# Router spread, groups and down products of the expert stage rearranged in a ViT tower

### Which function is being tuned?

```python
h = tokenizer(x)                                   # patches -> 64 images x 49 tokens x 128
h = h + attention(layernorm(h))                    # 8 heads of 64
x = layernorm(h)
probs = softmax(x @ Wg)                            # 8 experts
top_p, _ = top_k(probs, 2); top_p = top_p / sum(top_p)
for i in range(2):                                 # every expert runs on both weighted inputs
    w_in = x * top_p[..., i:i + 1]
    g = gelu(einsum('btd,edf->ebtf', w_in, W1) + b1)      # 8 x 512 = 32 chunks of 128 rows
    out = out + einsum('ebtf,efd->btd', g, W2) + b2_sum
h = h + out
```

### What was edited?

The router spreads only the gap of the two logits; r and 1 / (1 + r) are made from the spread rows on ScalarE, and the input is multiplied by 1 / (1 + r) on GpSimd before the experts. In the expert stage one VectorE product by r makes the second branch, from one PSUM bank into the next. The stage goes in 7 groups of 448 tokens. After the first group every odd chunk has a split down product; its Gelus are two instructions, VectorE adds and rounds it, and GpSimd makes the low part.

```diff
-    weights_sum, weights_first, weights_second, weights_diag x2   (DVE, per group)
-    spread(g, 0), spread(g, 1)                                    (PE, per group)
-    keep_scales x2, router_ratio, keep_input                      (ACT, per group)
+    def gap_diagonal(dve, g):
+        nc.vector.tensor_tensor(gap_diag[:, :, :], gap[:, :].unsqueeze(2).broadcast_to([QT, 4, QT]), ident..., ALU.mult)
+    def keep_ratio(act, g, bank):
+        nc.scalar.activation(ratios[:, g * T:g * T + T], psum[:, bank, 0:T], ACT.Exp)
+    def first_weight(act, g):
+        nc.scalar.activation(first[:, :], ratios[:, g * T:g * T + T], ACT.Ln, bias=ones[:, 0:1])
+        nc.scalar.activation(first[:, :], first[:, :], ACT.Exp, scale=-1.0)
+    def weighted_input(pool, g):
+        nc.gpsimd.tensor_tensor(normed[:, g * T:g * T + T], ffn_x[:, g % 2, :], first[:, :], ALU.mult)
...
+            FT = 448
+            FG = TOKENS // FT
+            def in_parts(n):
+                return n >= FC and n % 2 == 1
+            def bank(n):
+                return 2 * (n % PAIRS_OF_BANKS)          # PAIRS_OF_BANKS = 3
...
             def up(n):                                   # PE; three passes as before
+                    before = n - PAIRS_OF_BANKS
+                    if before >= 0:
+                        if in_parts(before):
+                            pe.wait_ge(whole_done, parts_up_to(before))
+                        else:
+                            pe.wait_ge(gelu_done, before + 1)
...
+                def second(n):                           # DVE
+                    dve.wait_ge(up_done, n + 1)
+                    nc.vector.tensor_tensor(psum[:, bank(n) + 1, 0:FT], psum[:, bank(n), 0:FT], ratios[:, tokens(n // FC)], ALU.mult).then_inc(second_done, 1)
+                def add_in_parts(n):
+                    b = parts_up_to(n) - 1
+                    dve.wait_ge(gelu_done, n + 1)
+                    nc.vector.tensor_tensor(whole[:, b % 2, :], psum[:, bank(n) + 1, 0:FT], half[:, b % 2, :], ALU.add).then_inc(whole_done, 1)
+                    dve.wait_ge(whole_done, b + 1)
+                    nc.vector.tensor_copy(hidden_hi[:, b % HALVES, :], whole[:, b % 2, :]).then_inc(hidden_hi_done, 1)
...
+                for n in range(CHUNKS):                  # DVE's order
+                    last_group(n)
+                    g, c = divmod(n, FC)
+                    second(n)
+                    if g == 0 and c % 2 == 0:
+                        low_w2(c // 2)
+                    if in_parts(n - 1):
+                        add_in_parts(n - 1)
+                    if c == FC // 2 and g + 1 < FG:
+                        split(g + 1)
+                    if c == LEAD + 1 and g:
+                        finish(g - 1)
...
+                def gelu(n):                             # ACT
+                    act.wait_ge(second_done, n + 1)
+                    if in_parts(n):
+                        nc.scalar.activation(half[:, b % 2, :], psum[:, bank(n), 0:FT], ACT.Gelu, bias=bias)
+                        here = psum[:, bank(n) + 1, 0:FT]
+                        nc.scalar.activation(here, here, ACT.Gelu, bias=bias).then_inc(gelu_done, 1)
+                        return
+                    nc.scalar.activation(act_out[:, a % 3, :, :], psum[:, bank(n):bank(n) + 2, 0:FT], ACT.Gelu, bias=bias).then_inc(gelu_done, 1)
...
+                for n in range(CHUNKS):                  # POOL
+                    if in_parts(n - 1):
+                        low(n - 1)                       # hidden_lo = whole - hidden_hi
+                    if not in_parts(n):
+                        add(n)
```

More of the change, by code:

```diff
@@ L99, in vit_tower @@
         rstd3 = square3
-        ffn_x = sb("ffn_x", [128, T])
+        ffn_x = sb("ffn_x", [128, 2, T])
+        first = sb("first", [128, T])
+        centred = sb("centred", [128, T])
         two = ctx.enter_context(ExitStack())
@@ L322, in weights_diag, with router_top @@
-            def weights_diag(dve, g, i):
-                dve.wait_ge(small_done, 4 * g + 4)
-                nc.vector.tensor_tensor(weight_diag[:, 4 * i:4 * i + 4, :], weight[:, i, :].unsqueeze(2).broadcast_to([QT, 4, QT]),
-                                        ident[0:QT, 0:QT].unsqueeze(1).broadcast_to([QT, 4, QT]), ALU.mult).then_inc(diag_done, 1)
[L327 to L332, removed]
+            def router_top(dve, g, bank):
+                for t in range(4):
+                    done = nc.vector.max(out=top[:, t, :], in_=psum[0:QT, bank, 8 * t:8 * t + 8])
+                done.then_inc(top_done, 1)
+                dve.wait_ge(top_done, g + 1)
+                if g:
+                    dve.wait_ge(diag_done, g)
+                nc.vector.tensor_tensor(gap[:, :], top[:, :, 1], top[:, :, 0], ALU.subtract).then_inc(small_done, 1)
@@ new lines, in first_weight @@
+            def first_weight(act, g):
+                act.wait_ge(ratios_done, g + 1)
+                if g:
+                    act.wait_ge(ffn_in_done, g)
+                nc.scalar.activation(first[:, :], ratios[:, g * T:g * T + T], ACT.Ln, bias=ones[:, 0:1]).then_inc(first_log, 1)
+                act.wait_ge(first_log, g + 1)
+                nc.scalar.activation(first[:, :], first[:, :], ACT.Exp, scale=-1.0).then_inc(first_done, 1)
+            def weighted_input(pool, g):
+                pool.wait_ge(first_done, g + 1)
+                nc.gpsimd.tensor_tensor(normed[:, g * T:g * T + T], ffn_x[:, g % 2, :], first[:, :], ALU.mult).then_inc(ffn_in_done, 1)
@@ L693, in norm_ffn @@
                     dve.wait_ge(rstd3_done, g + 1)
[L694 to L703, removed]
+                    if g >= 2:
+                        dve.wait_ge(ffn_in_done, g - 1)
+                    nc.vector.tensor_tensor(ffn_x[:, g % 2, :], psum[:, X1, 0:T], rstd3[:, :], ALU.mult).then_inc(ffn_x_done, 1)
                 def slot(g, j, odd):
-                    weigh_last = j == 0 and exists(g - 3)
-                    if weigh_last:
-                        weights_sum(dve, g - 3)
                     if exists(before(g, j, 3)):
@@ L726, in slot @@
                         rope(g, j, Q, COS)
[L727 to L730, removed]
+                    if j == 0 and exists(g - 3):
+                        gap_diagonal(dve, g - 3)
                     if j == 1 and exists(g + 1):
@@ L823, in slot @@
                         rope_sum(g, j, K)
+                    if j == 2 and exists(g - 3):
+                        weighted_input(pool, g - 3)
                 split_w1(0)
@@ L1067, in slot_tail @@
                     if j == 0 and exists(g - 3):
-                        spread(g - 3, 0)
+                        spread(g - 3)
                     if j == 1 and exists(g - 2):
@@ L1153, in vit_tower, with parts_up_to, sums_up_to, groups_in @@
             result_done = sem("result_done")
-            stored = sem("stored")
+            stored = [sem(f"stored{i}") for i in range(2)]
             SUM = (6, 7)
[L1157 to L1160, removed]
-            def in_parts(c):
-                return c % SPLIT_EVERY == SPLIT_EVERY - 1
-            def part_count(g, c):
-                return FC // SPLIT_EVERY * g + c // SPLIT_EVERY
+            TAIL = 7
+            CENTRE_AT, VAR_AT, LOGITS_AT, SPREAD_AT = 2, 5, 12, 18
+            CHUNKS = FC * FG
+            def in_parts(n):
+                return n >= FC and n % 2 == 1
+            def parts_up_to(n):
+                return sum(in_parts(m) for m in range(n + 1))
+            def sums_up_to(n):
+                return n + 1 - parts_up_to(n)
+            def bank(n):
+                return 2 * (n % PAIRS_OF_BANKS)
+            def groups_in(g):
+                return -(-(g + 1) * FT // T)
+            def tokens(g):
+                return slice(g * FT, g * FT + FT)
             block = own.enter_context(nc.Block())
@@ new lines, in up, with down @@
+                    pe.matmul(to, w1_lo[:, ws], f_hi[:, g % 2, :], start=False, stop=True).then_inc(up_done, 1)
+                def down(n):
+                    g, c = divmod(n, FC)
+                    if c == 0 and g >= 2:
+                        pe.wait_ge(result_done, g - 1)
+                    to = psum[:, SUM[g % 2], 0:FT]
+                    if in_parts(n):
+                        if g == 1:
+                            pe.wait_ge(w2_lo_done, c // 2 + 1)
+                        b = parts_up_to(n) - 1
+                        pe.wait_ge(hidden_lo_done, b + 1)
+                        pe.matmul(to, w2_hi[:, c // 2, :], hidden_hi[:, b % HALVES, :], start=False, stop=False)
+                        pe.matmul(to, w2_hi[:, c // 2, :], hidden_lo[:, b % HALVES, :], start=False, stop=False)
+                        pe.matmul(to, w2_lo[:, c // 2, :], hidden_hi[:, b % HALVES, :], start=False, stop=(c == FC - 1)).then_inc(down_done, 1)
@@ L1201, in down @@
                         return
-                    pe.wait_ge(hidden_done, FC * g + c + 1)
```

(166 more changed lines are left out.)

283 lines of the change are left out of this document (103 added, 180 removed).

### Where does the old version spend its time?

How to read it: one execution, slowest core, us unless ns; L and a number is a source line. 1 busy time by engine, 2 the same in 40 slices (tenths; PEclk the granted TensorE clock), 3 DMA queues, 4 the chain that set the end, 5 groups by cost and what they waited for, 6 DMA issues and landing times.

```text
span 633.6 us, 16756 instructions
## 1 busy us (share of the span) xinstructions
PE 584.9 (92%) x5894; PEld 451.9 (71%) x5967; DVE 494.8 (78%) x776; ACT 434.1 (69%) x688; POOL 460.6 (73%) x443
## 2 busy tenths in 40 slices
PE   2779999899999999999888899999999999999997
PEld 1445657778787777776666687878878787887885
DVE  4214356677878778786589999999999999999995
ACT  0136547556656466565588888888888888887885
POOL 0036077787867667686065998989989898998996
PEclk9979999799989989898989999999999999999999
DMA  8968661111111112121210000000000000000000
GB/s 197 227 179 220 186 163 66 63 64 70 66 54 66 55 63 69 54 73 35 81 54 1 2 14 1 14 1 1 13 0 13 0 0 13 0 13 0 14 1 13
DMA packets 19833, 35.09 MB, mean 55 GB/s; under 512 B 3372, under 2 KB 13220, under 8 KB 19772
## 3 DMA queue, kind: packets, MB, share of 16 engines
q1 hardware_dynamic: 19052, 32.92, 17.8%
q10 hardware_dynamic: 720, 1.32, 0.8%
HBM read 19.78 MB, written 1.61 MB: 34 GB/s over the span
## 4 chain that ended last, share of the span: by engine, by line
PE 31%; issue 8%; DVE 6%; ACT 3%; POOL 2%; DMA 1%; POOLq 0%; DVEq 0%; ACTq 0%
PE psum L1205 12%; PE psum L1184 5%; PE psum L1186 5%; PE psum L1185 5%; DVE scaled L1270 4%; POOL hidden L1419 2%; PE psum L1198 2%; DVE hidden_lo L1286 2%; ACT act_out L1355 1%; PE psum L1200 1%; PE psum L1199 1%; DMA w_sb<-in_w 1%; ACT L1355 0%; DVE f_hi L1261 0%; DVE weight_diag L324 0%
## 5 line engine op out<-in xcount | busy, mean ns | idle before, releaser
L1419 POOL TENSOR_TENSOR hidden<-act_out 128x392 f32<-128x392 f32 x256 | 276.2, 1097 | 51.0 <-ACT act_out L1355 44.9
L1355 ACT ACTIVATE act_out<-scaled,vec 128x784 f32<-128x784 f32 x256 | 237.6, 946 | 46.2 <-DVE scaled L1270 22.4
L1270 DVE TENSOR_TENSOR scaled<-psum,scales 128x784 f32<-128x784 f32 x256 | 243.5, 969 | 13.8 <-PE psum L1186 8.3
L1205 PE MATMUL psum<-hidden,w_sb 128*128 128x392 f32 x384 | 157.9, 494 | 0.0
L1184 PE MATMUL psum<-f_hi,w_hi 128*128 (+1 forms) x256 | 144.6, 565 | 1.9 <-DVE f_lo L1263 1.3
L792 POOL TENSOR_TENSOR early<-early,swapped 128x392 f32<-128x392 f32 x64 | 68.8, 1076 | 41.1 <-DMA swapped<-early 40.3
L1186 PE MATMUL psum<-f_hi,w_lo 128*128 (+1 forms) x256 | 87.4, 341 | 0.0
L1185 PE MATMUL psum<-f_lo,w_hi 128*128 (+1 forms) x256 | 87.3, 341 | 0.0
L655 DVE TENSOR_TENSOR early<-psum,const 128x392 f32<-128x392 f32 x128 | 68.1, 558 | 20.5 <-PE psum L891 13.3
L1205 PEld LDWEIGHTS psum<-hidden,w_sb 128*128 128x128 f32 x384 | 70.9, 190 | 0.8
L1184 PEld LDWEIGHTS psum<-f_hi,w_hi 128*128 128x128 f32 x256 | 48.4, 189 | 30.2 <-DVE f_lo L1263 2.0
(11 more groups left out here) (163 smaller groups left out, 1203.8 us busy)
## 6 DMA issues: line engine op xcount, KB each, us to landing
swapped<-early SPq DMA_DIRECT2D x128, 98.0 KB, 2.0
patch<-in_patches SPq DMA_DIRECT2D x32, 367.5 KB, 4.8
scales<-in_w SPq DMA_DIRECT2D x8, 256.0 KB, 5.2
w_sb<-in_w SPq DMA_DIRECT2D x8, 256.0 KB, 4.4
early<-in_inner_w SPq DMA_DIRECT2D x3, 600.0 KB, 8.0
out<-result SPq DMA_DIRECT2D x8, 196.0 KB, 1.9
scales<-in_w_qkv ACTq DMA_DIRECT2D x1, 768.0 KB, 9.4
wo_sb<-in_w_out ACTq DMA_DIRECT2D x1, 256.0 KB, 8.8
```

The source lines that it names most:

```text
L1205: pe.matmul(to, w2_sb[:, c, :], hidden[:, c % HIDDEN, :], start=(c == 0), stop=False).then_inc(down_done, 1)
L1270: nc.vector.tensor_tensor(scaled[:, c % DEPTH, :].rearrange("p (i t) -> p i t", i=2), psum[:, c % DEPTH, 0:T].unsqueeze(1).broadcast_to([1 ...
L1355: nc.scalar.activation(act_out[:, c % DEPTH, :], scaled[:, c % DEPTH, :], ACT.Gelu, bias=vec[:, V_B1 + c:V_B1 + c + 1]).then_inc(gelu_done, 1)
L1419: nc.gpsimd.tensor_tensor(hidden[:, c % HIDDEN, :], act_out[:, c % DEPTH, 0:T], act_out[:, c % DEPTH, T:2 * T], ALU.add).then_inc(hidden_d ...
```

### What were the times without the change?

| | |
|---|---|
| median of 3 runs | 627.05 us |
| the profiled execution's own time, its span | 635.62 us, 633.6 us |
| busy: PE, DVE, ACT, POOL | 92%, 78%, 69%, 73% |
| first, last up product begins | 312.3 us, 624.1 us |
| 340 to 370 us, busy: PE, DVE, ACT, POOL | 26.58, 28.77, 25.43, 22.81 us |
| 400 to 600 us, busy: PE, DVE, ACT, POOL | 198.10, 190.91, 170.28, 182.88 us |
| granted clock, 400 to 600 us | 1.00 |
| chain that ended last, largest lines | L1205 12%, L1184 5%, L1186 5%, L1185 5% |

### What was expected?

The prediction took a VectorE-ScalarE loop to bound the expert stage, which grows 20 us from 321 to 341 us; the attention stage loses about 5 us. The sum, +15 us, led to a forecast of 641 us, range 622 to 656.

### What happened to the run time?

The kernel now needs 3.8% more time.

The changed kernel takes 653.12 us (median of 4 runs) where the kernel before takes 628.37 us beside it: ratio 1.038, 95% interval 1.032 to 1.044. The profiled executions are 653.24 us, span 651.4 us, and 635.62 us, span 633.6 us.

The account below looks back on a forecast made before the run.

Parts of the forecast that it names:

- main reason: Expert stage: a closed loop of VectorE and ScalarE, 2.95 us a pair, takes over as limit from TensorE's 2.58 us.
- TensorE's work gets smaller: Expert stage: TensorE needs about 1.29 us a chunk, 289 us for 224 chunks against about 300, gaining some 10 us.
- The loop in groups two to seven: VectorE's second products, sum and copy with ScalarE's two Gelus: 2.95 us a pair of chunks, 283 us for 96 pairs.
- The splits of the input: Expert stage, VectorE: six splits stand in the same order and add up to 1.5 us each, 8 us in all.
- The first group: Expert stage: no split down products, so 32 x 1.36 us and a start, 47 us.
- The tail: End of the expert stage: 3 us.
- The attention part: Attention stage: loses one spread product and several small VectorE steps a group, about 5 us less.
- The counter-case: Expert stage: Gelu half 0.54 us, no hand-overs, loop 2.65 us, kernel 615 us; faster by over 1% had chance 0.15.

### Why was the prediction right?

The forecast was 641 us, 622 to 656, slower with a chance of 0.72; measured were 653.12 us and a ratio of 1.038. The direction and its main reason held; the time was 12 us short, and the terms of the sum were off in both directions.

In the traces the expert stage took 349.6 us, where the forecast had 341: the first group was 17 us longer than forecast, the six later groups 14 us shorter, the tail 6 us longer. The stage began 10.5 us sooner, where the forecast had 5. So the traces differ by 17.8 us, close to the forecast's 15; a good part of that closeness is luck, as large errors cancel. The timed runs differ by 24.8 us, and the traces do not explain the 7 us in between. Added to the 627.05 us of the kernel before, the forecast's 15 us also give 642 us, not 641.

The main cause of the measured slowdown is the order of work on VectorE. It stood in closed loops with ScalarE, in the first group and in the later six, so that neither engine nor TensorE could run at its own pace: in the later groups a pair of chunks took 2.79 us, where TensorE needed 2.57. With only the rounded copy moved behind VectorE's next second product (the product by r that makes the second branch), the kernel fell from a ratio of 1.038 to 0.999 (632.99 us); with the low parts of the second weights made two chunks later as well, to 0.978 (619.77 us). No instruction was taken out in either.

**TensorE's work gets smaller, and that is not what counts.** The forecast was 2.58 us a pair of chunks; 2.57 us was measured once the copy had been moved. The saving was real and unused: the changed kernel ran at 2.79 us a pair. With all down products plain, which gives TensorE more to do (2.70 us a pair), the kernel took a ratio of 1.005, less than the changed kernel's 1.038.

**The loop in groups two to seven.** The forecast was: second product, two Gelus, sum, copy, next second product, 2.95 us a pair. The steps were the right ones. It was 2.79 us, mostly because the two Gelus of 0.63 and 0.60 us took 1.13 us together, not 1.24, and the next product started 0.31 us after the copy's start, not 0.38. In the Trainium skill, "ScalarE: Activation LUTs", section "What ACT_TABLE_LOAD costs", back-to-back activations overlap by about 93 ns; the 0.10 us here agrees. Over 96 pairs the term was 15 us too large.

**The splits of the input stand in the same order.** Each group's input is split into a high and a low part on VectorE. The forecast had up to 1.5 us each, 8 us for six. The subtraction took 1.44 us and the rounding 0.39 us, 1.83 us together, and one of the six falls into the first group. Splits and pairs together ran 277 us (275.6 us from the 33rd up product to the last, plus one chunk), where the forecast had 291.

**The first group: the step that failed in size.** The forecast took it at TensorE's pace, 32 x 1.36 us and a start, 47 us. Its 32 up products took 63.9 us. Even in the kernel before they took 49 us, at 392 columns, where a later group took 37.2 us. The first group has no split down products, but a loop of the same kind: VectorE made the low part of a second weight behind the product of the same chunk, and waited for ScalarE's Gelu and high part. From 310 to 362 us it waited 26.7 us there, in twelve places. With those low parts made two chunks later the 32 up products took 52.7 us. A second part goes with TensorE's clock: the changed kernel ran 13.6 us of the group at 1.2 GHz, and there its passes started 0.37 to 0.38 us apart for 0.20 us:

```profile
313.32 0.57 PE L1183 MATMUL psum<-f_lo,w_hi 128*128 128x448 f32 x1
313.70 0.57 PE L1184 MATMUL psum<-f_hi,w_lo 128*128 128x448 f32 x1
...
316.83 0.36 PE L1183 MATMUL psum<-f_lo,w_hi 128*128 128x448 f32 x1
317.02 0.36 PE L1184 MATMUL psum<-f_hi,w_lo 128*128 128x448 f32 x1
```

With both pieces of work moved, the group ran at the full clock and its 32 up products took 49.6 us, 3 us above the forecast. That leaves little for ScalarE's other work there, five loads of its tables at 1.28 us each and the last router's steps. That the waits for VectorE and ScalarE made the clock fall is argued, not shown: TensorE was busy 2.3 of 5.8 us, 4.6 of 6.6 us and 3.0 of 6.7 us ahead of the three falls, and no run changed the clock alone.

**The tail.** Forecast 3 us. From the last up product's begin, plus one chunk, to the end it was 8.7 us (642.7 to 651.4). The kernel before already had 9.5 us from its last up product's begin to the end (624.1 to 633.6), so this could have been read beforehand.

**The attention part.** Forecast 5 us, measured 3 to 6 us (206.6 us from the last tokens to the first up product, against 209.2 and 212.4 us in two traces before). Other kernels with the same attention part took 206.2 to 210.5 us there, so this gain is not clear of the spread. The whole change made the expert stage start 10.5 us sooner. The larger share, 5 to 8 us, came from a part of the diff that the forecast did not price: VectorE no longer waits 9.1 us for the attention constants ahead of its first normalised tokens. With those constants early again the stage began 6.2 us later, but the timed runs could not tell the two kernels apart (ratios 1.039 and 1.038).

**The counter-case.** The forecast said the kernel would take 615 us if a Gelu half took 0.54 us and hand-overs vanished, with a loop of 2.65 us; its own terms give 2.70. A Gelu half took 0.60 to 0.63 us, but as the two overlap they cost 1.13 us, near the 1.08 that this needed. The loop stayed at 2.79 us. With the copy out of the loop and the first group's order mended the kernel took 619.77 us, a ratio of 0.978, so TensorE's gain was there to be had.

What stays open: the two traces differ by 17.8 us, while the ratio of the timed runs is worth 24 us. The kernel before was timed at 625 to 641 us over all chips, and its two traced executions took 635.62 and 634.63 us, in the upper part; its start, which hangs on transfers from memory, differed by 3 us between them. Starting the first Gelu before the second product, which would also shorten the loop, was not tried.

### What carries over to other kernels?

Add up, for each engine, not only its busy time but every closed path through two engines' lists: start at an instruction, follow its waits to the next time the same instruction comes, and divide by the chunks in between. Two engines that each wait for the other in the same stretch are the sign of such a loop in a profile. The cure can be an order: an instruction that nobody needs at once goes behind the one that the other engine waits for, and a wait for something made this turn becomes a wait for something made the turn before. Do this for the first turn of a stage too, where the one-off preparations stand in the same lists.

### What did the runs show of the hardware?

When VectorE and GpSimd met, one waited. The same copy of 448 columns from SBUF to SBUF took 0.39 us in the changed kernel and 0.38 to 1.05 us, median 0.77, after it had been moved. All copies in each kernel (ns: shortest, median, longest):

```profile
L1257 DVE CAST hidden_hi<-whole x96: 393/394/605, 371.2 to 645.8; 128x448 fp32r<-128x448 f32 x96
```

```profile
L1260 DVE CAST hidden_hi<-whole x96: 379/773/1048, 372.2 to 623.9; 128x448 fp32r<-128x448 f32 x96
```

In its old place it mostly ran while GpSimd waited for it; in the new one GpSimd is in the middle of a sum (GpSimd's timeline of the kernel with the copy moved):

```profile
499.70 1.16 POOL L1365 TENSOR_TENSOR hidden<-act_out 128x448 f32<-128x448 f32 x1
501.18 1.15 POOL L1375 TENSOR_TENSOR hidden_lo<-whole,hidden_hi 128x448 fp32r<-128x448 f32 x1 [0.33 <-DVE hidden_hi L1260]
```

The copy that starts at 500.17 us ends at 501.11 us, 0.25 us after GpSimd's sum at 500.86 us. The copies that start at 482.18, 489.90 and 505.30 us, 0.77, 0.83 and 0.99 us long, also end 0.24 to 0.26 us after the sum that runs beside them: the length of the copy follows the end of the sum. In the Trainium skill, "SBUF — State Buffer", section "Who interferes with whom", a copy on VectorE can contend with GpSimd for a shared pair of ports, and one of the two then waits for the whole instruction; the trace agrees, 0.94 us for 0.39. By the same section a VectorE instruction with two SBUF inputs contends with a GpSimd instruction that reads SBUF: the input's low part took 0.63 us once, at 301.1 us while GpSimd was idle, and 1.43 to 1.45 us the other six times, each beside a GpSimd instruction. VectorE's sums and products with one input in PSUM stayed at 0.61 to 0.63 us in both kernels, and writing the product to PSUM cost no more than the 0.62 us forecast from 0.56 us at 392 columns. The copy's added time fell into VectorE's idle time, so the move still gained.

TensorE's granted clock fell to 1.2 GHz in stretches of 3.4 to 6.8 us of the changed kernel's first group. Two kernels with the same work up to the 33rd up product, the ones with the low parts moved alone and with both pieces moved, had 10.2 us and none of it in their first groups, and took 52.7 and 49.6 us for the same 32 up products. So a few microseconds between two kernels can be the clock's, and the granted clock of the stretch has to be read before an edit is credited with them.
